# Pauses between the row gathers of a graph network's MLP stage

## Chip, cores, metric

One Trainium2 chip, one core. The metric is the device time of one execution, in microseconds (us).

## What is computed

A graph of 6250 nodes and 200000 edges goes through four stages: an attention network of four layers, an MLP over edges, a weighted and a plain sum over neighbours, each followed by a residual and a layer norm. The change lies in the second:

```
def _L1_gnn_ref(x, edge_index, edge_feat, W1, b1, W2, b2, W3, b3):
    source = edge_index[0]
    target = edge_index[1]
    edge = jnp.concatenate([x[source], x[target], edge_feat], axis=-1)
    h = jax.nn.relu(edge @ W1 + b1)
    h = jax.nn.relu(h @ W2 + b2)
    message = h @ W3 + b3
    msum = jax.ops.segment_sum(message, target, num_segments=n)
    ...
    return x + update
```

Node vectors are 48 wide, edge features 16, the hidden layer 128, all float32.

## The kernel before

The stages run one after the other, each in a block of its own with its own semaphores, and a barrier of all engines between blocks. The MLP stage is `mlp_pass`. Its edges are sorted by target, padded to 128 x 1564 and laid out so that partition p holds 1564 edges in a row. They are worked through in 46 chunks of C = 34 columns (23 trips of a hardware loop, PAIRS, with two chunks in each, one for each buffer b). For one chunk:

- **POOL (GpSimd)** runs `pool_gathers` (L610). It waits until buffer b is free (`s_used[b]`), copies 34 columns of row numbers into `staged` (L616), and issues 34 indirect DMAs (`gather`, L594), each of which brings one row of 48 values for each of 128 partitions from `table2` in HBM into `xin[b][:, c, 0:48]`. Nothing makes it wait between the gathers. It then goes on to the next chunk in the other buffer.
- **SP (SyncE)** loads the edge features and `fill_d` (the target's vector at the head of each run of equal targets), once `s_used[b]` says that the buffer is free, and stores the sums.
- **DVE (VectorE)** copies the edge features into `xin` (L2290), and spreads the target vectors along the run with 48 scans of 34 columns (`scan_columns`, L769) into `xin[b][:, :, 48:96]`, then raises `s_join`. It copies TensorE's results out of PSUM into `val` (L2295), raises `s_used[b]` (L2297: this frees `xin[b]`), and then makes the running sums of the messages with 48 more scans (L769, `mlp_sums`). Only then does it begin the next chunk.
- **PE (TensorE)** waits for all 34 gathers of the chunk (`s_rows[b]`) and for `s_join`, and then runs nine steps of a software pipeline of transposes (L2232) and three matmuls (L2238, L2243, L2248), with ScalarE (ACT) evicting in between (L2266, L2270, L2274).

So the gathers of chunk n+2 may begin when chunk n has left its buffer, and they run while chunk n+1 is computed.

Another stage, the pass over edges (`edge_pass`, tiles named `edges_`), gathers with the same line L594, and it has pauses among its gathers: two in every eight. The helper for that, and the optional arguments of `pool_gathers` which `mlp_pass` leaves at None, are already in the file:

```
                if idle is not None and c and c % RUN == 0:
                    rest_pool(nc.gpsimd, pool, idle, s_idle, (t * 2 + b) * ((C - 1) // RUN) + c // RUN, s_turn)
                gather(nc, rows[b][:, c, 0:width], table, staged[:, b, c:c + 1]).then_inc(s_rows[b], 16)
...
def rest_pool(g, pool, idle, s_idle, count, s_turn):
    g.iota(idle[:], [[1, REST]], base=0, channel_multiplier=0, allow_small_or_imprecise_dtypes=True).then_inc(s_idle, 1)
    pool.wait_ge(s_idle, count)
    pool.sem_inc(s_turn, 1)
```

with REST = 1000 (L47) and RUN = 3 (L48). The `if` is L622, the iota L629, its wait L630.

Of the kernel before, what the change touches and what calls it, by code (L numbers as in the profile page):

```python
# [13 lines left out]
P = 128  # L14
N = 6250
E = 200000
P = 128
# [29 lines left out]
REST = 1000  # L47
# [545 lines left out]
def gather(nc, out, table, index):  # L593
    return nc.gpsimd.indirect_dma_start(out=out, out_offset=None, in_=table,  # L594
                                        in_offset=bass.IndirectOffsetOnAxis(ap=index, axis=0))
# [14 lines left out]
def pool_gathers(nc, pool, index, staged, rows, width, table, s_staged, s_rows, used, s_turn, idle=None, s_idle=None):  # L610

    with pool.Fori(0, PAIRS) as t:
        for b in range(2):
            for s, n in used[b]:
                pool.wait_ge(s, (t + 1) * n)
            nc.gpsimd.tensor_copy(staged[:, b], index[:, bass.ds((t * 2 + b) * C, C)]).then_inc(s_staged, 1)  # L616

            pool.wait_ge(s_staged, t * 2 + b + 1)

            pool.sem_inc(s_turn, 1)  # L620
            for c in range(C):
# [3 lines that stand above are left out]
# [1545 lines left out]
def mlp_pass(nc, k, i):  # L2170

    X = 2 * F + EF
    with ExitStack() as ctx:
        ph = Phase(nc, ctx, "mlp")
        staged = ph.sb("staged", [P, 2, C], I32)
        xin = [ph.sb(f"xin{b}", [P, C, X]) for b in range(2)]
        fin = [ph.sb(f"fin{b}", [P, C, F]) for b in range(2)]
        edge = [ph.sb(f"edge{b}", [P, C, EF]) for b in range(2)]
# [7 lines left out]
        s_w, s_init, s_staged, s_step, s_join, s_turn = (ph.sem(n) for n in ("s_w", "s_init", "s_staged", "s_step", "s_join", "s_turn"))  # L2186
        s_rows, s_load, s_used, s_sums, s_stored = ([ph.sem(f"{n}{b}") for b in range(2)] for n in ("s_rows", "s_load", "s_used", "s_sums", "s_stored"))
# [4 lines left out]
        @block.gpsimd  # L2192
        def _(pool):
            gather(nc, init[:], k.table2, k.first[0][:, 0:1]).then_inc(s_init, 16)
            pool.wait_ge(s_init, 16)
            pool_gathers(nc, pool, k.other[0], staged, xin, F, k.table2, s_staged, s_rows,
                         [[(s_used[b], 1)] for b in range(2)], s_turn)

        @block.sync
        def _(sp):  # L2200
# [278 lines left out]
def program(nc, i, out):  # L2479
# [15 lines left out]
    with ExitStack() as ctx:  # L2495
# [62 lines left out]
        k.tail = sb("tail", [P, F])  # L2558
        next_tables(nc, k, 0, out, i)
        mlp_pass(nc, k, i)  # L2560
        collect(nc, k, 0, k.sum, F, k.tail[:, 0:F], k.agg2, False, "collect_mlp")
        k.w_a, k.dloc = sb("w_a", [P, NS * GR]), sb("dloc", [P, NS * GR], BF16)
# [35 lines left out]
```

## Time and profile before

| | us |
|---|---|
| median of 2 runs (19243.81 to 19255.63) | 19249.72 |
| the profiled execution | 19243.81 |
| span of its trace, first to last instruction | 19242.2 |

Over the whole span PE is busy 54%, DVE 61%, ACT 26% and POOL 52%. These are averages over many stages with different limits. The MLP stage takes about 2,236 us of the span, from 14357 to 16593 us. In the rows, a name such as `mlp_xin` is a tile, L769 a line of the file, and "<-" in the idle column names what ended the idle time. "issue" is time in which the engine waited for nothing that the profile shows. "DVEq" and the like are an engine's own instruction queue. Positions are us from the start of the span.

### The profile page before, as it was taken

What the parts mean: (1) busy time and instruction counts of PE and PEld (TensorE: products, weight loads), DVE (VectorE), ACT (ScalarE), POOL (GpSimd) and SP (SyncE); (2) the same over time, 40 slices, a digit from 0 to 9 for tenths busy, and PEclk for the clock granted to TensorE, in tenths of its full rate; (3) what the DMA queues carried; (4) which work ended last, traced back from release to release, by engine and by line L of the source; (5) the groups of instructions that cost most, each with busy time, mean ns of one, the idle gap of its engine ahead of it and who ended that gap; (6) DMA issues with size and microseconds to landing.
All of it is one profiled execution on the core that took longest, in us unless ns stands there. A gap on an engine that the chain in (4) does not pass through costs nothing. (4 is left out here: it accounts for less than half of the span.)

```text
span 19242.2 us, 412373 instructions
## 1 busy us (share of the span) xinstructions
PE 10453.7 (54%) x122618; PEld 8399.9 (44%) x122618; DVE 11712.0 (61%) x28337; ACT 4926.8 (26%) x14465; POOL 9998.8 (52%) x11405
## 2 busy tenths in 40 slices
PE   1000046666666655994798489569915555324223
PEld 1000023333333314894697489559814444223223
DVE  4065046666666683996499379749934444458658
ACT  0000012222222203452454245235403333210110
POOL 4677777777777701451354145125427666572570
PEclk9995555555555556996899699779957777656556
DMA  8994554444444435552654355265512222234334
GB/s 62 93 286 59 66 67 65 66 65 65 66 66 66 65 68 159 141 140 51 192 140 110 120 156 140 51 196 140 131 48 59 58 58 59 61 118 154 100 106 142
DMA packets 2671465, 1951.71 MB, mean 101 GB/s; under 512 B 787834, under 2 KB 2449042, under 8 KB 2670285
## 3 DMA queue, kind: packets, MB, share of 16 engines
q1 hardware_dynamic: 1922578, 1150.35, 24.7%
q0 software_dynamic: 309216, 536.66, 15.6%
q10 hardware_dynamic: 439512, 262.80, 6.7%
q8 instruction: 72, 1.18, 0.0%
q14 instruction: 87, 0.71, 0.0%
HBM read 1287.52 MB, written 723.39 MB: 105 GB/s over the span
## 5 line engine op out<-in xcount | busy, mean ns | idle before, releaser
L594 POOL DMA_INDIRECT attend_rows<-key_rows,attend_fetch_now x1824 | 1967.8, 1079 | 1045.6 <-POOL attend_fetch_now L1587 743.6
L594 POOL DMA_INDIRECT edges_rows<-raw,edges_perm_now x1824 | 1957.4, 1073 | 984.9 <-issue 448.7
L594 POOL DMA_INDIRECT keys_rows<-table,keys_staged x1564 | 1663.0, 1063 | 499.6 <-issue 463.0
L1652 PE MATMUL attend_seg<-attend_rows,attend_hot 128*128 128x49 f32 x14592 | 1805.3, 277 | 61.6 <-issue 38.0
L594 POOL DMA_INDIRECT mlp_xin<-table,mlp_staged x1564 | 1519.5, 972 | 499.5 <-issue 462.0
L1652 PEld LDWEIGHTS attend_seg<-attend_rows,attend_hot 128*128 128x128 f32 x14592 | 1717.6, 193 | 94.7 <-issue 67.9
L1032 PE MATMUL edges_ps_t<-ident,edges_attr 128*40 128x128 f32 x1824 | 425.7, 414 | 2226.4 <-ACT edges_attr L1087 2226.4
L600 POOL DMA_INDIRECT messages<-spread_out,spread_place_now x912 | 1169.8, 1283 | 393.9 <-issue 225.8
L1032 PEld LDWEIGHTS edges_ps_t<-ident,edges_attr 128*40 128x40 f32 x1824 | 243.4, 143 | 2337.5 <-issue 2256.7
L1462 POOL COPY expand_table<-k 128x156 bf16 x912 | 289.4, 317 | 1861.8 <-PEq L1476 786.9
L1491 PE MATMUL expand_ps<-expand_table,expand_oht 128*128 128x52 bf16 x21888 | 805.0, 203 | 671.1 <-ACT expand_out L1513 572.7
L2378 PE MATMUL spread_ps<-spread_table,spread_oht 128*128 128x48 bf16 x10944 | 459.7, 214 | 1286.6 <-DVE spread_msg L2396 537.7
L1687 ACT ACTIVATE attend_hot<-attend_lane_hot,attend_share 128x128 f32<-128x128 fp8e4 x3648 | 1156.3, 388 | 0.1
L1707 DVE TENSOR_REDUCE attend_mraw<-attend_top 128x2 f32<-128x1024 f32 x912 | 1108.3, 1215 | 8.2 <-PE attend_top L1632 8.2
L1491 PEld LDWEIGHTS expand_ps<-expand_table,expand_oht 128*128 128x128 fp8e4 x21888 | 775.2, 109 | 701.1 <-issue 701.1
L1619 PE MATMUL attend_qx<-attend_table,attend_oht 128*128 128x90 bf16 x21888 | 1057.6, 204 | 42.3 <-DMA attend_oht<-src_hots 42.2
L1619 PEld LDWEIGHTS attend_qx<-attend_table,attend_oht 128*128 128x128 fp8e4 x21888 | 1024.2, 101 | 43.4 <-issue 43.4
L2378 PEld LDWEIGHTS spread_ps<-spread_table,spread_oht 128*128 128x128 fp8e4 x10944 | 444.2, 117 | 1302.2 <-issue 1302.2
L1531 DVE COPY expand_out<-expand_ps 128x208 f32<-128x208 f32 x912 | 342.0, 375 | 1055.5 <-PE expand_ps L1491 1055.5
L1045 PE MATMUL edges_ps<-edges_eT,edges_w 40*48 40x512 f32 x912 | 876.4, 1063 | 109.3 <-ACT edges_eT L1104 109.3
L1632 PE MATMUL attend_top<-identb,attend_s_hi 128*128 128x128 bf16 x7296 | 914.2, 219 | 2.1 <-DVE attend_s_lo L1729 2.0
L1632 PE MATMUL attend_top<-identb,attend_s_lo 128*128 128x128 bf16 x7296 | 914.9, 219 | 0.0
(512 smaller groups left out, 26770.6 us busy)
## 6 DMA issues: line engine op xcount, KB each, us to landing
key_rows<-expand_out ACTq DMA_DIRECT2D x304, 624.0 KB
attend_ea<-edge_attrs SPq DMA_DIRECT2D x912, 160.0 KB
tally_rows<-messages SPq DMA_DIRECT2D x152, 864.0 KB, 4.8
expand_oht<-dst_hots SPq DMA_DIRECT2D x304, 384.0 KB, 3.5
attend_oht<-src_hots SPq DMA_DIRECT2D x912, 128.0 KB
attend_lane_hot<-src_hots_by_edge SPq DMA_DIRECT2D x912, 128.0 KB
raw<-keys_rows ACTq DMA_DIRECT2D x46, 1445.0 KB
messages<-keys_zeros SPq DMA_DIRECT2D x171, 384.0 KB
```

The costliest lines, as they stand in the source:

```text
L594: return nc.gpsimd.indirect_dma_start(out=out, out_offset=None, in_=table, in_offset=bass.IndirectOffsetOnAxis(ap=index, axis=0))
L600: return nc.gpsimd.indirect_dma_start(out=table, out_offset=bass.IndirectOffsetOnAxis(ap=index, axis=0), in_=rows, in_offset=None, bounds_ ...
L1032: ins = nc.tensor.transpose(ps_t[q][0:RBF, c * P:(c + 1) * P], attr[p][:, m, c * RBF:(c + 1) * RBF], k.ident[:])
L1045: mm(ps_1[0:F, :], w1[:], eT[1 - q][:], start=True, stop=True).then_inc(s_1, 1)
L1491: ins = nc.tensor.matmul(ps[u][:, c * KROW:(c + 1) * KROW], oht8[b][:, u, c::GR], table[b][:, u, j, :], start=(j == 0), stop=(j == 2))
L1531: nc.vector.tensor_copy(out[b][:, u, :], ps[u][:, 0:GR * KROW]).then_inc(s_evd, 1)
L1619: ins = mm(qx[b % 2][:, u, c * QROW:(c + 1) * QROW], oht8[b][:, u, c::GR], table[b % 3][:, u, j, :], start=(j == 0), stop=(j == 2))
L1632: ins = mm(top[:, u, c * P:(c + 1) * P], part[p % 2][:, u, c:c + 1].to_broadcast([P, P]), k.identb[:], start=False, stop=(c == GR - 1 and ...
L1652: ins = mm(seg2[:, u, 0:SUMS], hot[p % 2][:, u, c, :], rows4[p][:, u, c, 0:SUMS], start=(c == 0), stop=(c == GR - 1))
L1687: ins = nc.scalar.activation(hot[p][:, 1, c, :], lane_hot8[r][:, 1, c, :], ACT.Copy, scale=share[p][:, 1, c:c + 1])
L1707: ch.step(v.tensor_reduce(mraw[:], top[:], AX, ALU.max))
L2378: ins = nc.tensor.matmul(ps[u][:, c * F:(c + 1) * F], oht8[b][:, u, c::GR], table[b][:, u, j, :], start=(j == 0), stop=(j == 2))
```

## The change

`mlp_pass` gets one more tile, `idle` (128 x 1000 float32), and one more semaphore, and hands them to `pool_gathers`. That turns on the pause of `rest_pool` in the MLP stage: ahead of columns 3, 6, ..., 33 of each chunk, so (34 - 1) // 3 = 11 times in a chunk and 11 x 46 = 506 times in all, POOL writes 1000 numbers per partition into `idle`, which nobody reads, and waits for its own write before it issues the next gather. The gathers stay as they are. No other stage is touched.

```
@@ -2173,6 +2173,7 @@
         ph = Phase(nc, ctx, "mlp")
         staged = ph.sb("staged", [P, 2, C], I32)
+        idle, s_idle = ph.sb("idle", [P, REST]), ph.sem("s_idle")
         xin = [ph.sb(f"xin{b}", [P, C, X]) for b in range(2)]
@@ -2194,7 +2195,7 @@
             pool_gathers(nc, pool, k.other[0], staged, xin, F, k.table2, s_staged, s_rows,
-                         [[(s_used[b], 1)] for b in range(2)], s_turn)
+                         [[(s_used[b], 1)] for b in range(2)], s_turn, idle, s_idle)
```

## Rows read from the trace of the kernel before

**Rows 1.** Grouped instructions, edge pass, then MLP stage: xcount | busy, mean ns | idle
```profile
L594 POOL DMA_INDIRECT edges_rows<-raw,edges_perm_now x1824 | 1957.4, 1073 | 984.9 <-issue 448.7
...
L594 POOL DMA_INDIRECT mlp_xin<-table,mlp_staged x1564 | 1519.5, 972 | 499.5 <-issue 462.0 <-POOL mlp_staged L616 36.9 <-DVEq L2297 0.6
...
L2290 DVE COPY mlp_xin<-mlp_edge 128x544 f32<-128x544 f32 x46 | 23.3, 507 | 17.5 <-DVE mlp_sums L769 11.3 <-DMA mlp_fin<-fill_d 5.4
L616 POOL COPY mlp_staged<-other 128x34 int32 x46 | 9.8, 213 | 144.8 <-DVEq L2297 142.8 <-DMA mlp_init<-table,first 2.0
```

**Rows 2.** Waits of POOL's queue, MLP stage: us in total, times, longest
```profile
POOL mlp_xin L594 <- issue: 462.0, 1516, 0.3
POOL mlp_staged L616 <- DVEq L2297: 142.8, 40, 3.9
```

**Rows 3.** Waits of PE, MLP stage, same columns
```profile
PE mlp_ps_t L2232 <- DVE mlp_xin L769: 855.9, 44, 19.8
PE mlp_ps_t L2232 <- DMA mlp_xin<-table,mlp_staged: 210.5, 2, 190.9
```

**Rows 4.** Timeline, a steady chunk: start, us, engine line op [idle before <-releaser]
```profile
15006.10 0.21 POOL L616 COPY mlp_staged<-other 128x34 int32 x1 [3.86 <-DVEq L2297]
15006.19 9.02 DVE L769 TENSOR_TENSOR_SCAN mlp_sums<-keepr,mlp_sums,mlp_val 128x34 f32<-128x34 f32 x48 [0.33 <-DVE mlp_val L2295]
...
15015.60 9.01 DVE L769 TENSOR_TENSOR_SCAN mlp_xin<-keep,mlp_xin,mlp_fin 128x34 f32<-128x34 f32 x48
...
15024.75 1.95 PE L2232 MATMUL mlp_ps_t<-ident,mlp_xin 128*112 128x128 f32 x8 [19.18 <-DVE mlp_xin L769]
...
15049.28 0.95 POOL L594 DMA_INDIRECT mlp_xin<-table,mlp_staged  x1 [0.30 <-issue]
...
15053.71 0.21 POOL L616 COPY mlp_staged<-other 128x34 int32 x1 [3.48 <-DVEq L2297]
```

**Rows 5.** Timeline, end of the first chunk
```profile
14403.77 0.22 POOL L616 COPY mlp_staged<-other 128x34 int32 x1
...
14405.46 1.95 PE L2232 MATMUL mlp_ps_t<-ident,mlp_xin 128*112 128x128 f32 x8 [190.91 <-DMA mlp_xin<-table,mlp_staged]
```

**Rows 6.** Timeline, last chunk
```profile
16530.46 0.95 POOL L594 DMA_INDIRECT mlp_xin<-table,mlp_staged  x1 [0.30 <-issue]
...
16553.91 1.95 PE L2232 MATMUL mlp_ps_t<-ident,mlp_xin 128*112 128x128 f32 x8 [19.18 <-DVE mlp_xin L769]
```

**Rows 7.** Timeline of POOL in the edge pass, about one pause
```profile
2556.48 0.95 POOL L594 DMA_INDIRECT edges_rows<-raw,edges_perm_now  x1 [0.30 <-issue]
2557.74 0.95 POOL L594 DMA_INDIRECT edges_rows<-raw,edges_perm_now  x1 [0.31 <-issue]
2558.71 0.98 POOL L629 IOTA edges_idle<- 128x1000 f32 x1
2560.49 0.96 POOL L594 DMA_INDIRECT edges_rows<-raw,edges_perm_now  x1 [0.81 <-POOL edges_idle L629]
```

**Rows 8.** Timeline, edge pass: VectorE beside a pause
```profile
2719.60 1.25 DVE L1174 TENSOR_TENSOR edges_hot_s<-edges_rows,iota 128x1024 fp8e4<-128x1024 f32 x1 [1.94 <-PE edges_ps_s L1062]
...
2720.56 0.98 POOL L629 IOTA edges_idle<- 128x1000 f32 x1
2720.78 0.79 DVE L1175 COPY edges_val<-edges_rows 128x8 f32<-128x8 f32 x1
```

**Rows 9.** Instructions of a tile, edge pass: xcount, ns min/median/max, first and last start
```profile
L629 POOL IOTA edges_idle<- x456: 978/978/990, 2558.7 to 6734.3; 128x1000 f32 x152
...
L1142 DVE COPY sloc<-edges_rows x228: 171/172/1532, 2570.0 to 6741.6; 128x8 f32 x112, 128x8 f32<-128x8 f32 x2
...
L1174 DVE TENSOR_TENSOR edges_hot_s<-edges_rows,iota x228: 1217/1226/1297, 2592.1 to 6760.7; 128x1024 fp8e4<-128x1024 f32 x114
```

**Rows 10.** Stretches: us, busy (x) of PE, PEld, DVE, ACT, POOL, clock, DMA share
```profile
2558.00:6734.00 4176.00, 2636.67 (x15396) 1628.39 (x15396) 2612.20 (x5879) 1003.80 (x2723) 2973.80 (x3179) 0.50 0.47 66
...
14357.00:16593.00 2236.00, 1301.50 (x6348) 888.05 (x6348) 993.27 (x4878) 781.17 (x1242) 1530.18 (x1611) 0.78 0.22 57
```

More of the change, by code:

```diff
@@ L2175, in mlp_pass @@
         staged = ph.sb("staged", [P, 2, C], I32)
+        idle, s_idle = ph.sb("idle", [P, REST]), ph.sem("s_idle")
         xin = [ph.sb(f"xin{b}", [P, C, X]) for b in range(2)]
@@ L2196, in _ @@
             pool_gathers(nc, pool, k.other[0], staged, xin, F, k.table2, s_staged, s_rows,
-                         [[(s_used[b], 1)] for b in range(2)], s_turn)
+                         [[(s_used[b], 1)] for b in range(2)], s_turn, idle, s_idle)
         @block.sync
```

## The prediction

> **What bounds the kernel now.** I read the page first, for which engine is busy in which part, then the groups of instructions and the waits of the MLP stage alone, and last the timeline of two of its chunks, because the change touches nothing outside that stage. The groups show POOL's work there: 1564 gathers of 972 ns, 462.0 us of gaps between them, 36.9 us of gaps after the copy of row numbers, and 9.8 us for the 46 copies [rows 1, 2]. That is 1519.5 + 462.0 + 36.9 + 9.8 = 2028.2 us, or 44.09 us a chunk. The timeline shows how long a chunk lasts: the copy L616 starts at 15006.10 and again at 15053.71, so 47.61 us [rows 4]. The difference is POOL's idle time ahead of that copy, 142.8 us in 40 waits and 0.6 us more behind it on the first gathers, all for VectorE's release of the buffer [rows 1, 2].
>
> So VectorE and TensorE set the pace in turn. A steady round is a serial chain: 9.02 us of scans over the sums, a copy, 9.01 us of scans into `xin`, then TensorE's burst from 15024.75 to the release of the buffer at about 15053.7 [rows 4]. TensorE waits 44 times for the scan of `xin` and only twice for gathers (the start of the stage, 190.9 us, is one of them) [rows 3]. The reader is to see that POOL is second, and by how little: its last gather of the round starts at 15049.28 and is issued by 15050.23, some 3.5 us before the next release [rows 4]. That is the whole cover that the pauses find in a round.
>
> There is a second cover, which serves once. The rows of the last chunk are issued by 16530.46 + 0.95 = 16531.41, and TensorE takes them up at 16553.91 [rows 6]. In the first chunk, where TensorE did wait for the gathers, it started 1.69 us after the last one was issued (14403.77 to 14405.46) [rows 5]. So the rows lie ready 16553.91 - 16531.41 - 1.69 = 20.8 us early.
>
> **What the change adds.** It removes nothing. It adds 11 pauses a chunk, 506 in all. The MLP stage has never run one, but the edge pass runs the same helper among the same kind of gathers. Two gathers in a row start 1.26 us apart there (2556.48, 2557.74). With a pause between them it is 2.75 us (2557.74, 2560.49): the iota starts when the gather before it has ended, takes 0.98 us, and the next gather begins 0.81 us after it, for POOL waits for its own write [rows 7]. One pause costs 1.49 us of POOL. The iota is as constant as can be, 978 to 990 ns over 456 of them, with VectorE busy beside it 63% of that stretch (2612 of 4176 us) [rows 9, 10].
>
> - A pause could cost less only if the iota or the 0.81 us lay beside the issue of a gather. In these rows they don't.
> - POOL's time per chunk becomes 44.09 + 11 x 1.49 = 60.48 us. That is more than 47.61, so POOL takes over as the bound. It never waits for a buffer any more: chunk n's burst ends some 31 us after its rows are issued (1.69 us, and 28.96 us of burst) [rows 4, 5], and POOL asks for that buffer only 60 us after them.
> - What queues behind the pause: the remaining gathers of the chunk, and with them TensorE, which waits for all 34. SP's loads hang on `s_used` and so on VectorE, not on POOL. They are issued early in either case. No other queue is passed.
> - The 506 pauses add 506 x 1.49 = 753.9 us to POOL. Off that go the waits that vanish, 143.4 us, and the 20.8 us by which the last rows were early: 753.9 - 143.4 - 20.8 = **589.7 us**. The same from the two ends: TensorE starts the first chunk at 14405.46 + 16.4, and the last one 45 x 60.48 = 2721.6 us later, at 17143.5, which is 589.6 us after 16553.91. What follows that start (a burst, the last sums, the later stages) is as before.
>
> **What I cost at nothing, and its cover.** VectorE's chain keeps its length of 47.61 us in a round of 60.48, so it has 12.87 us to spare. Some of its operations get longer beside a pause: a copy of eight numbers per partition took 0.79 us and ended when the iota did, and the worst grew from 172 to 1532 ns, by 1.36 us [rows 8, 9]. The operation with two tensor inputs next to it took 1.25 us, within its usual 1217 to 1297 ns [rows 8, 9]. In the MLP stage the copy L2290 is of the first kind, once a round: at most 46 x 1.36 = 63 us in all, hidden by 46 x 12.87 us. The scans have two tensor inputs. The evictions L2295 read PSUM, and no row shows one beside a pause: from 0 to 1.36 us each, and no more than 11 a round, which is the third rival. The Trainium skill (SBUF — State Buffer, section "SBUF: two separate sides") has VectorE and GpSimd take one port pair by an exclusive lock, for VectorE only where it runs a two-port mode, or reads two SBUF tensors against a GpSimd operation that itself reads SBUF. By that rule L2290 is held and neither the scans nor the PSUM evictions are, since an iota reads nothing. The trace agrees as far as it goes (0.79 us against 1.25 us unchanged) [rows 8].
>
> TensorE's gap before each burst grows from 19 to 60.48 - 28.96 = 31.5 us. The granted clock of the stage is 0.78 [rows 10], between its two levels (1.2 and 2.4 GHz). Eight transposes took 1.95 us after a gap of 19.18 us and the same 1.95 us after one of 190.91 us [rows 4, 5], so a gap between those should start the burst no slower. If it did, the burst would have 12.87 us to grow before anyone waited.
>
> The gathers may change a little in length. They are 972 ns on average and 0.95 us at their shortest kind [rows 1, 4]. All at 0.95 would take 34 us off. The average of the edge pass, 1073 ns [rows 1], would put 158 us on. That pass keeps the DMA engines busy 47% of the time, this stage 22% [rows 10], and fewer gathers per us will not raise it. I keep 972.
>
> **The sum.** It is made against the profiled execution, 19243.81 us, which lies 5.9 us below the median of the two. 19243.8 + 589.7 = 19833.5, and I say **19834 us**, 3.1% slower.
>
> **Rivals.**
>
> 1. *The cover renews, no change (19244 us).* TensorE takes up its rows 20.8 us after they landed. If every chunk could spend that, a pause bill of 16.4 us would vanish in 3.1 + 20.8 us. For it: TensorE waits for VectorE 44 times and for gathers twice [rows 3]. Against it: POOL issues one chunk after the other on one queue, so lateness adds up, and only its idle time ahead of L616 (3.1 us a round) pays it back. The point from which it decides is a bill of 3.1 us a round, or 0.28 us a pause; the row has 1.49.
> 2. *Gathers get longer (up to 19992 us).* Had they the edge pass's mean, 158 us come on top. For it: that pass has pauses and still has slow gathers. Against it: its traffic is twice this stage's.
> 3. *VectorE takes over (up to 19930 us).* If each of the 11 pauses of a round held an operation of VectorE's chain for the full 1.36 us, the chain would be 47.61 + 15.0 = 62.6 us, 2.1 us above POOL's, and 45 rounds give 94 us. It starts to count when the pauses cost the chain over 12.87 us a round. Against it: the scans, 18 of its 47.6 us, seem immune, and TensorE's part is not VectorE's at all. By the Trainium skill's rule above only one copy a round is exposed, and the result would be the forecast.
> 4. *Faster.* The pauses let the DMA queue drain and the gathers speed up. At most 34 us can be had that way, against 590. To be faster by 2% it would take 385 us, and nothing in the stage offers them.
>
> **How the numbers follow.** Forecast 0.86, no change 0.06, longer gathers 0.04, VectorE 0.03, faster 0.01. About 2% is what a measurement of this kernel can tell from no change; the forecast is 3.1%, and rivals 2 and 3 are slower still, so slower has 0.93, same 0.06, faster 0.01. The range goes from 19780 us (all gathers at 0.95 us, and a pause at 1.45 instead of 1.49 us, 20 us) to 19930 us (the end of rival 3, and over half of rival 2). The no-change case stays outside it: its 0.06 and half of rival 2 are less than 2 in 10.
>
> **What would show it.** In the trace of the changed kernel: 506 iotas of 0.98 us in the stage, gaps of 0.81 us behind them and 0.30 us elsewhere; POOL's waits for VectorE ahead of L616 gone; the copy L616 every 60.5 us; TensorE waiting for the gathers in all 46 chunks and no longer for the scan; the stage about 2826 us long, and every other stage unchanged. I am wrong if POOL still waits ahead of L616, if the round is not 60.5 us, or if gathers average over 1.0 us.

## The result, and the profile after

The changed kernel took 19803.65 us (median of 2 runs, 19783.07 to 19824.24) against 19249.72 us before: a ratio of 1.029, with a 95% interval of 1.026 to 1.032. It is slower, by 554 us. With more executions, on another chip (e1 below), the ratio was 1.0316, interval 1.0301 to 1.033, and the difference 614 us. The forecast of 590 us (ratio 1.031) lies between the two.

The MLP stage alone answers more exactly. I measure it from the start of its first indirect DMA (`mlp_init`) to the start of the next stage's (`collect_mlp_here`). Before, that was 14356.9 to 16597.3, or 2240.4 us. In the trace of the changed kernel it is 15023.0 to 17860.5, or 2837.5 us: 597.1 us more. This traced execution has a span of 20537.4 us, longer than any timed run, since its other stages took some 700 us more than in the trace of before (666 us of them ahead of the MLP stage, where no instruction differs). The trace of e1, the same kernel, has no such excess: its span is 19910.2 us, and its MLP stage starts at 14430.2. The cause of the excess is not known, and that is why I compare stage with stage.

The groups of instructions of the MLP stage, as in [rows 1] (xcount | busy, mean ns | idle before, releaser):

```profile
L594 POOL DMA_INDIRECT mlp_xin<-table,mlp_staged x1564 | 1519.9, 972 | 757.6 <-POOL mlp_idle L629 399.4 <-issue 321.6 <-POOL mlp_staged L616 36.6
L629 POOL IOTA mlp_idle<- 128x1000 f32 x506 | 496.8, 982 | 4.6
...
L2291 DVE COPY mlp_xin<-mlp_edge 128x544 f32<-128x544 f32 x46 | 21.6, 469 | 17.3 <-DVE mlp_sums L769 11.4 <-DMA mlp_fin<-fill_d 5.1
L616 POOL COPY mlp_staged<-other 128x34 int32 x46 | 10.1, 220 | 2.3 <-DMA mlp_init<-table,first 2.0
```

POOL's sum is now 1519.9 + 757.6 + 496.8 + 4.6 + 10.1 = 2789.0 us, or 60.63 us a chunk where it was 44.09. The gathers have not changed at all (972 ns, as in [rows 1]). What is new is 501.4 us of iotas with what precedes them, and 757.6 - 499.5 = 258.1 us more of gaps ahead of the gathers. Together that is 759.5 us, 1.50 us for each of 506 pauses.

The waits of POOL's queue, as in [rows 2], and of PE, as in [rows 3] (us in total, times, longest):

```profile
POOL mlp_xin L594 <- POOL mlp_idle L629: 399.4, 506, 0.8
POOL mlp_xin L594 <- issue: 321.6, 1012, 1.3
```

```profile
PE mlp_ps_t L2233 <- DMA mlp_xin<-table,mlp_staged: 1668.7, 46, 207.4
```

No wait of POOL for VectorE (DVEq L2297 in [rows 2]) is left. TensorE waited twice for gathers before and 44 times for VectorE's scan; it now waits for the gathers in all 46 chunks.

One round in the timeline, as in [rows 4], with the last pause of a chunk:

```profile
15450.67 0.22 POOL L616 COPY mlp_staged<-other 128x34 int32 x1
...
15452.36 1.95 PE L2233 MATMUL mlp_ps_t<-ident,mlp_xin 128*112 128x128 f32 x8 [33.09 <-DMA mlp_xin<-table,mlp_staged]
...
15481.20 9.04 DVE L769 TENSOR_TENSOR_SCAN mlp_sums<-keepr,mlp_sums,mlp_val 128x34 f32<-128x34 f32 x48 [0.33 <-DVE mlp_val L2296]
...
15490.64 9.02 DVE L769 TENSOR_TENSOR_SCAN mlp_xin<-keep,mlp_xin,mlp_fin 128x34 f32<-128x34 f32 x48
...
15506.07 0.95 POOL L594 DMA_INDIRECT mlp_xin<-table,mlp_staged  x1 [0.30 <-issue]
15507.33 0.95 POOL L594 DMA_INDIRECT mlp_xin<-table,mlp_staged  x1 [0.30 <-issue]
15508.28 0.99 POOL L629 IOTA mlp_idle<- 128x1000 f32 x1
15510.06 0.97 POOL L594 DMA_INDIRECT mlp_xin<-table,mlp_staged  x1 [0.79 <-POOL mlp_idle L629]
15511.03 0.22 POOL L616 COPY mlp_staged<-other 128x34 int32 x1
...
15512.67 1.95 PE L2233 MATMUL mlp_ps_t<-ident,mlp_xin 128*112 128x128 f32 x8 [32.09 <-DMA mlp_xin<-table,mlp_staged]
```

The copy L616 starts at 15450.67 and again at 15511.03, so a round lasts 60.36 us (47.61 before). VectorE is done with the input of the next burst at 15490.64 + 9.02 = 15499.66, and TensorE begins only at 15512.67: VectorE's chain has 13.0 us to spare in each round. TensorE starts 1.64 us after the last gather was issued (15510.06 + 0.97), about as it did in the first chunk of before (1.69 us) [rows 5]. With a pause between them, two gathers start 15510.06 - 15507.33 = 2.73 us apart, and without one 1.26 us.

The last chunk, as in [rows 6], and the stage as a stretch, as in [rows 10]:

```profile
17814.29 0.97 POOL L594 DMA_INDIRECT mlp_xin<-table,mlp_staged  x1 [0.79 <-POOL mlp_idle L629]
...
17816.83 1.95 PE L2233 MATMUL mlp_ps_t<-ident,mlp_xin 128*112 128x128 f32 x8 [32.56 <-DMA mlp_xin<-table,mlp_staged]
```

```profile
core 0: us, PE busy (x) PEld busy (x) DVE busy (x) ACT busy (x) POOL busy (x), PEclk, DMA share, GB/s
15023.00:17860.50 2837.50, 1296.62 (x6349) 881.86 (x6349) 994.63 (x4879) 780.21 (x1242) 2027.75 (x2118) 0.71 0.18 45
```

The granted clock fell from 0.78 to 0.71 as an average of the stage, with TensorE idle for longer between bursts. Its burst did not suffer: the first eight transposes take 1.95 us after a gap of 33.09 us too. The stretches of one burst and of the end of one gap show why, first in the kernel before, then in the changed one:

```profile
15024.70:15053.20 28.50, 28.44 (x138) 19.34 (x138) 2.86 (x8) 16.99 (x27) 19.43 (x21) 0.91 0.12 18
15067.00:15072.30 5.30, 0.00 (x0) 0.00 (x0) 5.30 (x29) 0.00 (x0) 4.08 (x5) 0.50 0.60 210
```

```profile
15452.30:15480.60 28.30, 28.21 (x138) 19.32 (x138) 2.87 (x8) 17.00 (x27) 20.64 (x23) 0.91 0.09 14
15502.00:15512.00 10.00, 0.00 (x0) 0.00 (x0) 0.00 (x0) 0.00 (x0) 6.98 (x8) 0.50 0.10 15
```

At the end of the gap the granted clock is 0.50 in both kernels, the lower of its two levels, and over the burst it averages 0.91 in both. The longer gap adds time at the lower level, in which TensorE has nothing to do.

### The profile page after: what moved, and what is told of

It is laid out like the page before. It is cut to its first block and busy times, and to the rows that moved or that the text cites. A ratio compares the mean times of both kernels' runs of the same rounds, so it can differ in the third digit from the quotient of the medians.

```text
span 20537.4 us, 413891 instructions
## 1 busy us (share of the span) xinstructions
PE 10575.6 (51%) x122618; PEld 8403.7 (41%) x122618; DVE 11669.1 (57%) x28337; ACT 4919.9 (24%) x14465; POOL 10469.6 (51%) x11911
## 5 line engine op out<-in xcount | busy, mean ns | idle before, releaser
L594 POOL DMA_INDIRECT attend_rows<-key_rows,attend_fetch_now x1824 | 1837.0, 1007 | 1048.8 <-POOL attend_fetch_now L1587 726.8
L594 POOL DMA_INDIRECT mlp_xin<-table,mlp_staged x1564 | 1519.9, 972 | 757.6 <-POOL mlp_idle L629 399.4
L2379 PE MATMUL spread_ps<-spread_table,spread_oht 128*128 128x48 bf16 x10944 | 561.3, 214 | 1221.2 <-DVE spread_msg L2395 408.7
L2296 DVE COPY mlp_val<-mlp_ps 128x192 f32<-128x192 f32 (+1 forms) x414 | 143.5, 347 | 1804.8 <-PE mlp_ps L2249 1614.4
L2233 PE MATMUL mlp_ps_t<-ident,mlp_xin 128*112 128x128 f32 x1564 | 290.1, 322 | 1668.7 <-DMA mlp_xin<-table,mlp_staged 1668.7
L1587 POOL COPY attend_fetch_now<-fetch 128x2 int32 x912 | 168.2, 184 | 1725.9 <-PE attend_seg L1652 1676.2
L2233 PEld LDWEIGHTS mlp_ps_t<-ident,mlp_xin 128*112 128x112 f32 x1564 | 228.7, 170 | 1750.5 <-issue 1726.6
```

Of the source, the lines that this page charges most:

```text
L1587: nc.gpsimd.tensor_copy(fetch_now[:, b], k.fetch[:, bass.ds((t * RING + b) * 2, 2)]).then_inc(s_now, 1)
L2233: ins = nc.tensor.transpose(ps_t[q][0:X, c * P:(c + 1) * P], xin[b][:, s * COLS + c, :], k.ident[:])
L2379: ins = nc.tensor.matmul(ps[u][:, c * F:(c + 1) * F], oht8[b][:, u, c::GR], table[b][:, u, j, :], start=(j == 0), stop=(j == 2))
```

## The experiments

Times are medians, with "before" measured on the same chip beside each run. The table gives the forecast and the measurement, of the whole as a ratio and of the MLP stage in us more or less than the 2240.4 us of before, each stage taken between the same two instructions.

| run | ratio (95%) | forecast ratio | stage, measured | stage, forecast |
|---|---|---|---|---|
| e1, the change | 1.0316 (1.0301 to 1.033) | 1.031 | +592.9 | +590 |
| e2, 2 pauses a chunk | 1.001 (1.0 to 1.0019) | 1.000 | +6.0 | 0 |
| e3, 5 pauses a chunk | 1.0097 (1.0079 to 1.0116) | 1.0093 | +176.9 | +178.5 |
| e4, join first, no pauses | 0.9909 (0.9894 to 0.9924) | 0.9915 | -163.6 | -164 |
| e5, short iota | 1.0093 (1.0076 to 1.011) | 1.009 | +171.9 | +175 |
| e6, late wait | 1.0143 (1.0126 to 1.016) | 1.018 | +260.3 | +342 |
| e9, changed, few scans | 1.0313 (1.0296 to 1.0331) | 1.031 | +619.9 | +583 |
| e11, changed, join first | 1.0292 (1.0268 to 1.0315) | 1.031 | +592.1 | +590 |
| e7, no pauses in the edge pass | 0.9715 (0.9698 to 0.9731) | 0.965 | not touched | not touched |
| e10, e4 and e7 together | 0.9604 (0.9584 to 0.9624) | 0.962 | -165.3 | -164 |

### e1: the change, with more executions

The kernel is the changed one, with no further edit.

> The changed kernel again, in more rounds, beside the kernel before on the same chip. My theory (POOL takes over the MLP stage: 11 pauses of 1.49 us a chunk, less the 164 us of cover): 590 us more, ratio 1.031. If the stage grows by 590 us in the trace but the whole by only some 555 us, as the first two pairs of runs had it, the rest lies outside the stage (in the spread of the other stages from run to run). If the stage itself grows by only 555 us, the pause or the gathers are cheaper than I took them, by some 35 us in 506 pauses (0.07 us each).

Measured: 19911.93 us against 19297.94 us. The two ends of the stage, from the view of a tile's instructions (xcount: ns min/median/max, first and last start):

```profile
L594 POOL DMA_INDIRECT mlp_init<-table,first x1: 992/992/992, 14430.2 to 14430.2; - x1
```

```profile
L594 POOL DMA_INDIRECT collect_mlp_here<-sum_rows,cread x1: 946/946/946, 17263.5 to 17263.5; - x1
```

17263.5 - 14430.2 = 2833.3 us, 592.9 us more than before. So the stage grew by 593 to 597 us in two traces, 3 to 7 us more than forecast, while the whole grew by 554 us in one set of runs and 614 us in the other. The difference between the sets lies outside the stage. Kernels without the change show the same: the kernel before took 19297.94 us on this chip and 19134.68 us on another one.

### e2 and e3: where the cover ends

```
-                if idle is not None and c and c % RUN == 0:
-                    rest_pool(nc.gpsimd, pool, idle, s_idle, (t * 2 + b) * ((C - 1) // RUN) + c // RUN, s_turn)
+                if idle is not None and c and c % 12 == 0:
+                    rest_pool(nc.gpsimd, pool, idle, s_idle, (t * 2 + b) * ((C - 1) // 12) + c // 12, s_turn)
```

and the same with 6 in place of 12 for e3.

> Pauses only ahead of columns 12 and 24: two a chunk. The bill is 2 x 1.49 = 2.98 us a round, below the 3.48 to 3.9 us that POOL idles ahead of L616 in a steady round. My theory: the waits ahead of L616 shrink by 2.98 us, VectorE and TensorE still set 47.6 us a round, and nothing changes (19250 us, ratio 1.000). If a pause also cost something on another engine (an operation of VectorE's chain held by it, up to 1.36 us), two a chunk would give up to 46 x 2.7 = 125 us (1.0065).

> Pauses ahead of columns 6, 12, 18, 24 and 30: five a chunk, 230 in all. The bill is 7.45 us a round. My theory (cover only from POOL's idle time, 143 us, and once 20.8 us at the end): 230 x 1.49 - 164.2 = 178.5 us more, about 19428 us, ratio 1.0093. First rival (the 20.8 us between the landing of the rows and TensorE's start are a cover that renews each round): 7.45 is less than 3.1 + 20.8, so no change, 1.000.

Measured: 19315.9 us with two pauses and 19501.4 us with five, against 19297.94 us. With two pauses, the waits of TensorE and of POOL are:

```profile
PE mlp_ps_t L2233 <- DVE mlp_xin L769: 857.2, 44, 19.9
...
POOL mlp_staged L616 <- DVEq L2298: 15.5, 23, 0.9
```

TensorE still waits for VectorE 44 times, 857.2 us (855.9 us in [rows 3]). POOL's idle time for VectorE has gone from 142.8 us [rows 2] to 15.5 us: the 92 pauses have eaten it, and the stage grew by only 6.0 us. With five pauses TensorE waits for the gathers in every chunk:

```profile
PE mlp_ps_t L2233 <- DMA mlp_xin<-table,mlp_staged: 1245.9, 46, 198.5
```

The stage grew by 176.9 us. This is the run that rules out the first rival: a bill of 7.45 us a round would have fitted three times into the 23.9 us which that rival had for it. The 20.8 us by which the rows lie ready are a delay that can be used up once, not in every round.

### e4: a shorter chain on VectorE

In the kernel before, the copy and the scans of the next chunk's input are moved ahead of the sums of this one:

```
+            def join(t, b):
+                dve.wait_ge(s_load[b], (t + 1) * 32)
+                v.tensor_copy(xin[b][:, :, 2 * F:], edge[b][:, :, 0:EF])
+                scan_columns(nc, xin[b][:, :, F:2 * F], ...).then_inc(s_join, 1)
...
                 dve.wait_ge(s_3c, (t * 2 + b + 1) * STEPS + 2)
                 dve.sem_inc(s_used[b], 1)
+                dve.wait_ge(s_join, t * 2 + b + 1)
+                join(t + b, 1 - b)
                 dve.wait_ge(s_stored[b], (t + 1) * 16)
                 scan_columns(nc, sums[b], ...).then_inc(s_sums[b], 1)
```

> The kernel before, no pauses, with VectorE's order in a chunk changed: once the results of chunk n are copied out, it first makes the copy and the 48 scans into the input of chunk n+1, which TensorE waits for, and only then the 48 scans of the sums of chunk n, which nobody but the store waits for. TensorE's burst then starts 9.4 us after the last one instead of 18.9, and its own round would be about 38.2 us, below POOL's 44.09. My theory of the stage (POOL 44.09 us a round right behind the chain of 47.6): POOL takes over, its 143 us of waits go, and the 20.8 us at the end too: 19250 - 164 = 19086 us, ratio 0.9915. It can be no more, since POOL bounds it. Rival: TensorE's burst now stalls for evictions that queue behind the 9.0 us of sums; the first results come 9.75 us into the burst, so little should be lost, but if the whole 9.4 us came back inside the burst there would be no gain, 1.000.

Measured: 19112.4 us against 19297.94 us, 186 us less. The timeline of a round:

```profile
15430.15 9.01 DVE L769 TENSOR_TENSOR_SCAN mlp_xin<-keep,mlp_xin,mlp_fin 128x34 f32<-128x34 f32 x48
...
15439.08 9.14 DVE L769 TENSOR_TENSOR_SCAN mlp_sums<-keepr,mlp_sums,mlp_val 128x34 f32<-128x34 f32 x48
...
15446.07 1.95 PE L2232 MATMUL mlp_ps_t<-ident,mlp_xin 128*112 128x128 f32 x8 [16.88 <-DMA mlp_xin<-table,mlp_staged]
```

The scans for the next input now come first (15430.15) and the sums follow (15439.08). TensorE starts at 15446.07, while the sums still run, and what it waits for is the gathers. The stage shrank by 163.6 us, close to the idle time of POOL, 143.4 us, and the 20.8 us at the end together (164.2 us). The same two covers that the pauses used up are what a shorter chain can win, and no more.

### e5 and e6: what a pause is made of

e5 writes 8 numbers instead of 1000:

```
-        idle, s_idle = ph.sb("idle", [P, REST]), ph.sem("s_idle")
+        idle, s_idle = ph.sb("idle", [P, 8]), ph.sem("s_idle")
...
-    g.iota(idle[:], [[1, REST]], base=0, ...
+    g.iota(idle[:], [[1, idle.shape[1]]], base=0, ...
```

e6 keeps the 1000 and waits later (the semaphore is raised once at the start, so that each wait is for the iota before):

```
-                    rest_pool(nc.gpsimd, pool, idle, s_idle, (t * 2 + b) * ((C - 1) // RUN) + c // RUN, s_turn)
+                    pool.wait_ge(s_idle, (t * 2 + b) * ((C - 1) // RUN) + c // RUN)
+                    pool.sem_inc(s_turn, 1)
+                    nc.gpsimd.iota(idle[:], [[1, REST]], base=0, ...).then_inc(s_idle, 1)
```

> The changed kernel with its 506 pauses, but the iota writes 8 numbers per partition instead of 1000. An iota of one column took 0.14 us in the trace of before, so a pause should cost 0.14 + 0.81 + 0.02 - 0.30 = 0.67 us: the write itself is 0.84 us of the 1.49, and the wait for it with the restart of the queue the rest. My theory: 506 x 0.67 - 164.2 = 175 us more than before, ratio 1.009. If the pause is worth its price by something else than POOL's time (the gathers get longer when they come closer), the ratio stays nearer to 1.03.

> The changed kernel with its 506 iotas of 1000 numbers, but POOL waits for an iota only ahead of the next one, three gathers later, instead of right behind it. If the 0.81 us gap behind an iota is the wait for its own write, the gather then follows 0.30 us (or less) behind the iota, and a pause costs 0.98 to 1.0 us: 506 x 1.0 - 164.2 = 342 us more, ratio 1.018. If the gap stays 0.81 us whatever is waited for, the ratio stays 1.031.

Measured: 19305.46 us for e5 and 19401.85 us for e6, against 19134.68 us. POOL's timeline about a pause, first of e5, then of e6:

```profile
15402.39 0.95 POOL L594 DMA_INDIRECT mlp_xin<-table,mlp_staged  x1 [0.30 <-issue]
15403.34 0.16 POOL L629 IOTA mlp_idle<- 128x8 f32 x1
15404.29 0.96 POOL L594 DMA_INDIRECT mlp_xin<-table,mlp_staged  x1 [0.79 <-POOL mlp_idle L629]
```

```profile
15399.34 0.98 POOL L594 DMA_INDIRECT mlp_xin<-table,mlp_staged  x1 [0.30 <-issue]
15400.33 0.98 POOL L625 IOTA mlp_idle<- 128x1000 f32 x1
15401.48 0.97 POOL L594 DMA_INDIRECT mlp_xin<-table,mlp_staged  x1 [0.17 <-POOL mlp_idle L625]
```

The short iota takes 0.16 us, and the gap behind it is the same 0.79 us. So the gap doesn't depend on how much was written. In e6, where nothing waits for the iota, the gap is 0.17 us, shorter even than the 0.30 us between two gathers. I had left that 0.30 us in: a pause without its wait costs 0.98 + 0.01 + 0.17 - 0.30 = 0.86 us, not 1.0. 506 x 0.86 - 164.2 = 271 us is near the 260.3 us measured. Of the 1.49 us of a pause, the write of the other 992 numbers is thus some 0.83 us and the wait for it some 0.62 us.

### e9 and e11: does VectorE share the bound?

e9, from the changed kernel, puts one operation in the place of the 48 scans, so it leaves the running sums out:

```
-                    scan_columns(nc, sums[b], k.keepr[0][:, at], val[b][:], sums[1 - b][:, C - 1, :], F).then_inc(s_sums[b], 1)
+                    v.tensor_tensor(sums[b][:], val[b][:], val[b][:], ALU.max).then_inc(s_sums[b], 1)
```

e11 is the changed kernel with the edit of e4, and leaves nothing out.

> The changed kernel with the 48 scans over the sums of each chunk left out; one operation writes the messages themselves in their place, so the running sums and all that follows from them are missing from the output. VectorE's chain loses 9.0 us of scans for one operation of some 1.7 us, 7 us a round or 330 us in all. My theory: POOL sets the round with 60.5 us, and VectorE's 47.6 us are covered, so nothing changes but the 7 us behind the last chunk: ratio 1.031 as with the changed kernel. Third rival (VectorE has taken over, or shares the bound): up to 330 us less than the changed kernel, 1.014.

> The changed kernel, with VectorE's order of e4: the scans that TensorE waits for come ahead of the sums. It tests the cover of the changed kernel without leaving work out. In the kernel before this order brought 164 us of stage. My theory: with the pauses POOL sets 60.5 us a round, and a shorter chain (38 us instead of 47.6) brings nothing, so the stage stays 2833 us and the ratio 1.031. Third rival (VectorE bounds or shares the bound): up to 164 us come back, 1.023.

Measured: e9 19746.48 us against 19134.68 us, e11 19874.87 us against 19317.42 us. With 7 us less of VectorE's work in each round, e9 was no faster; with the order that won 164 us in the kernel before, e11 has the stage of e1 to within 1 us (2832.5 and 2833.3 us). VectorE doesn't bound the changed stage. e11's ratio of 1.0292 is a little below e1's, but its interval holds 1.031, and the stage says that the difference isn't there.

The stage of e9 is 27 us longer than that of e1 instead of 7 us shorter, and its gathers average 992 ns instead of 969 (1564 x 23 ns = 36 us). The longest took 2.62 us, where in e1 it was 1.22 us. The timeline shows why:

```profile
15455.58 1.86 DVE L2301 TENSOR_TENSOR mlp_sums<-mlp_val 128x1632 f32<-128x1632 f32 x1 [0.24 <-DVE mlp_val L2296]
15455.86 2.41 POOL L594 DMA_INDIRECT mlp_xin<-table,mlp_staged  x1 [0.30 <-issue]
...
15458.28 0.98 POOL L629 IOTA mlp_idle<- 128x1000 f32 x1
```

One operation with two inputs in SBUF, 1.86 us long in the trace, has a gather beside it that took 2.41 us instead of 0.95. The 48 short scans in its place hold a gather up by less at a time: in the changed kernel's round above, the gathers beside them took 0.97 to 1.09 us.

### e7 and e10: the pauses that were there already

```
                     for c in range(COL):
-                        if c in (3, 6):
-                            rest_pool(g, pool, idle, s_idle, n * 2 + c // 3, s_pool_turn)
                         gather(nc, rows[b][:, c, :], k.raw, perm_now[:, b, c:c + 1]).then_inc(s_rows[b], 16)
```

> The kernel before without the pauses that its edge pass has (456 of them, two in each group of eight gathers). In the trace of before POOL never waits for another engine there but for some 20 us, so by the theory of the MLP stage the pauses lie on the path: 456 x 1.49 = 679 us less, ratio 0.965. Rival: gathers there are at times held up (up to 2.0 us where 0.95 is usual, 1.07 on average), so the DMA queue is nearly full and the pauses stand where POOL would be held up anyway: the gathers get longer by what the pauses took, and little or nothing is gained, 1.00.

> The kernel before with both edits that made it faster: VectorE's order of e4 in the MLP stage, and no pauses in the edge pass as in e7. The two lie in different stages with a barrier between, so I expect the sum of their gains: 0.9 and 2.85% less, ratio 0.962. If the two shared something (the memory, the clock), it would be nearer to 0.97.

Measured: e7 18587.93 us against 19134.68 us, 547 us less. The pauses lie on the path there too, but 679 us had been forecast. The groups on POOL in the edge pass, first of e5 (which has that pass as before, on the same chip), then of e7:

```profile
L594 POOL DMA_INDIRECT edges_rows<-raw,edges_perm_now x1824 | 1907.1, 1046 | 984.9 <-issue 449.4 <-POOL edges_idle L629 326.9 <-POOL edges_perm_now L951 185.5
L600 POOL DMA_INDIRECT dst_lanes<-edges_dl,edges_place_now x456 | 487.2, 1068 | 139.7 <-issue 138.6 <-ACT edges_dl L1089 1.1
```

```profile
L594 POOL DMA_INDIRECT edges_rows<-raw,edges_perm_now x1824 | 1997.4, 1095 | 699.6 <-issue 493.1 <-POOL edges_perm_now L951 169.0 <-ACTq L1091 24.2
L600 POOL DMA_INDIRECT dst_lanes<-edges_dl,edges_place_now x456 | 552.5, 1212 | 142.4 <-issue 139.5 <-ACT edges_dl L1087 2.9
```

The iotas (452.5 us with their gaps, in e5) are gone, and 984.9 - 699.6 = 285.3 us of gaps with them, 738 us together. But 1824 gathers got longer by 49 ns (90 us) and 456 scatters by 144 ns (65 us), and two small copies of POOL by 29 us. 738 - 184 = 554 us, close to the 547 us. So the rival was right in kind and small in size: a quarter of the gain is given back, as POOL's DMAs are held up more when they follow each other closely. What holds them up (VectorE, which is now busier per us, or the DMA engines, whose busy share rose from 0.47 to 0.58) isn't told apart by these runs.

The size also differs from chip to chip. From the first gather of the edge pass to its last it was 4142.9 us in e5 and 3589.1 in e7, 553.8 us less. The same two forms of it in e11 and e10, on another chip, took 4178.9 and 3565.5 us, 613.4 us less. So a quarter is what was given back on one chip, and about a sixth of the 738 us on the other.

e10: 18552.44 us against 19317.42 us, 3.96% less. The gains add up within some 13 us (165 us in the MLP stage and 613 in the edge pass by the traces, 765 in the whole), and this version beats both kernels.

## Why the prediction was right

- **The bound and its cover.** Right. POOL was second by 3.1 us a round, and e2 fitted two pauses into that for 6 us of stage. The cover at the end counted once (e3), and both covers together were what e4 won back.
- **The price of a pause.** 1.49 us was taken from another stage. Between gathers in this one it is 1.47 us, and 1.50 us over the whole stage with what surrounds it. The split of that price was right for the part that e5 tested (forecast +175 us of stage, 171.9 measured); for e6 I kept a 0.30 us gap that goes as well, and forecast +342 us where 260 came.
- **The sum.** +589.7 us forecast, +597.1 and +592.9 us in the two traces. The few us over it are POOL's round: 60.63 us where 60.48 had been worked out, times 46.
- **The things costed at nothing.** The copy L2291 met a pause only once in its 46 times: it took 811 ns and ended 0.30 us after the iota. Its 597 ns at most in the kernel before were beside a gather, so gathers hold it up too.

```profile
15030.59 0.98 POOL L629 IOTA mlp_idle<- 128x1000 f32 x1
15031.06 0.81 DVE L2291 COPY mlp_xin<-mlp_edge 128x544 f32<-128x544 f32 x1 [5.10 <-DMA mlp_fin<-fill_d]
```

  Evictions from PSUM and the scans were not held up, as these two rows of the changed kernel show (xcount: ns min/median/max):

```profile
L769 DVE TENSOR_TENSOR_SCAN mlp_sums<-keepr,mlp_sums,mlp_val x2208: 255/267/354, 15116.3 to 17854.8; 128x34 f32<-128x34 f32 x184
L2296 DVE COPY mlp_val<-mlp_ps x414: 257/358/359, 15097.1 to 17845.6; 128x192 f32<-128x192 f32 x138
```

  Seventy of these evictions and 1232 of the scans ran beside an iota. One such eviction, of the usual length:

```profile
15476.25 0.98 POOL L629 IOTA mlp_idle<- 128x1000 f32 x1
15476.66 0.36 DVE L2296 COPY mlp_val<-mlp_ps 128x192 f32<-128x192 f32 x1 [2.42 <-issue]
```

  The evictions stay within 257 to 359 ns, the very values of the kernel without pauses (before: 257/358/359), so the third rival's term of up to 1.36 us each is zero here. No scan took over 354 ns, where a hold would have shown as up to 0.98 us more. The Trainium skill's rule that VectorE and GpSimd lock one port pair, and that an iota, which reads nothing, holds up neither a VectorE operation with two SBUF inputs nor a PSUM eviction (SBUF — State Buffer, section "SBUF: two separate sides"), agrees with both rows. It agrees with e9 as well, where the GpSimd operation, a gather, has its row numbers in SBUF and was the one that took longer. The copy held up costs nothing where VectorE has 13 us to spare; in e11 it is held more often, and that run's stage is no longer:

```profile
L2289 DVE COPY mlp_xin<-mlp_edge x46: 444/683/1882, 14408.0 to 17156.7; 128x544 f32<-128x544 f32 x46
```

  The longest of these was held by a gather and the iota behind it, one after the other, and ended 0.30 us after the iota:

```profile
16187.56 0.95 POOL L594 DMA_INDIRECT mlp_xin<-table,mlp_staged  x1 [0.30 <-issue]
16187.92 1.88 DVE L2289 COPY mlp_xin<-mlp_edge 128x544 f32<-128x544 f32 x1 [0.25 <-DVE mlp_val L2297]
16188.53 0.98 POOL L629 IOTA mlp_idle<- 128x1000 f32 x1
```

- **The gathers.** Taken as 972 ns, measured 972 and 969 ns. The second rival (1073 ns) did not come, and neither did any gain from a DMA queue that drains (fourth rival).
- **TensorE's clock.** A gap of 33 us before a burst starts it no slower than one of 19 us: 1.95 us for the first eight transposes in both. The granted clock stands at 0.50 ahead of both bursts, as the stretches above show.
- **What missed.** "Every other stage unchanged" did not hold for the traced execution of the changed kernel, whose other stages took some 700 us more, nor from chip to chip. The timed runs of the change span 554 to 614 us for that reason, about a stage that grew by 593 to 597 us. The edge pass's forecast (e7) was 132 us too high. Two readings were off without harm to the sum. The 1.36 us that a held copy was said to gain beside a pause came from two copies of 228 in the edge pass (1531 and 1532 ns), and each of those had the rest of a gather and then an iota beside it, as in e11. A pause alone explains only part of it. The two-input operation of [rows 8] started 0.96 us ahead of the iota and shared only its last 0.29 us with it, so that row alone said little; the rows of the scans above say more. TensorE's gap was 32.1 to 33.1 us in the round shown, not 31.5, as the 28.96 us taken off hold VectorE's last copies too.

## What to carry to other kernels

For a producer that runs a fixed distance ahead, ask how long it idles for a free buffer in each round. That is all that may be added to it each round; the time that its results lie ready is a cover that is used up once. A pause costs its write and the wait for it, so price both from a stage that has one. And where a queue already has pauses, take them out and measure: those of the edge pass cost 2.85% of the kernel.

## What the runs showed of the hardware that I had not expected

- GpSimd's gap behind an iota that it waits for is 0.79 us whether 8 or 1000 numbers are written, and 0.17 us where it doesn't wait, less than the 0.30 us between two gathers.
- A gather issued beside one two-input VectorE operation of 1.86 us took 2.41 us instead of 0.95. Beside the scans of 0.27 us the gathers shown took 0.97 to 1.09 us.
- POOL's DMAs got longer when the pauses between them went (1046 to 1095 ns for gathers, 1068 to 1212 ns for scatters, on one chip).
- A VectorE copy from SBUF to SBUF beside GpSimd's work was held by a gather and then by the iota behind it, 1.88 us where 0.44 is usual.
